# Reordering GpSimd, VectorE, ScalarE and TensorE work where attention hands over to the experts

## The diff under test

GpSimd clears CT (the token weights' table) and splits the low parts of the first two expert weight tiles after the mask of unit 19 of the last pass, and no longer after the sums of unit 15. Ahead of the first chunk, VectorE copies the first gates before it adds the last projected output. In the first chunk VectorE makes each tile's low part right after the tile's products, ahead of whatever else it does in that tile; the second batch's statistics are spread over tiles 0 and 1 and all that follows comes a tile later; ScalarE's square roots come a tile later, and its normalisation runs in four groups of two blocks (tiles 6 to 9) where there were two groups of four (tiles 5 and 6). The second batch's gates are transposed in tiles 16 and 17, not 15 and 16.

```diff
 # TensorE, first_chunk
-                    if j in (15, 16):
+                    if j in (16, 17):
                         pe.wait_ge(lg_read, 2)
-                        if j == 16:
+                        if j == 17:
                             pe.wait_ge(cbT_read, 3)
-                        transpose_gates(1, j - 15, spare)
+                        transpose_gates(1, j - 16, spare)
 # ScalarE
-                if not started and j == 1:
+                if not started and j == 2:
                     roots(NX + 2, HB, HB)
-                if not started and j == 4:
+                if not started and j == 5:
                     roots(NX + 3, HB, HB)
...
-                        if j in (5, 6):
-                            new_x_normalised(1, j - 5)
+                        if 6 <= j < 10:
+                            new_x_normalised(1, 2 * (j - 6), 2)
 # GpSimd, last attention pass
-                            if u == PU + 5:
+                            if u == PU + 9:
                                 pool.wait_ge(sel_ready, 1)
                                 pool.memset(CT[:].bitcast(F32), 0.0).then_inc(ct_zero, 1)
                                 expert_weights_low(0)
                                 expert_weights_low(1)
 # VectorE, ahead of the first chunk
+            gates_read(0, 0, PS[:, 5, :])
             add_out(B * G - 1, 1, 1)
-            gates_read(0, 0, PS[:, 5, :])
 # VectorE, first_chunk
                 for j in range(NT):
-                    hidden(j, j, FIRST_GATE_BANK[j], False)
                     if j == 1:
                         gates_read(0, 1, SD[:, 1, :])
-                    if j == 0:
-                        for half in range(2):
-                            attention_blocks(1, half)
+                    hidden(j, j, FIRST_GATE_BANK[j], False)
+                    hidden_low(j, j, False)
+                    if j in (0, 1):
+                        attention_blocks(1, j)
+                    if j == 1:
                         variances(1)
-                    if j == 1:
+                    if j == 2:
                         attention_factors(1)
-                    if j in (1, 2):
-                        new_x(1, j - 1)
-                    if j == 3:
+                    if j in (2, 3):
+                        new_x(1, j - 2)
+                    if j == 4:
                         new_x_stats(1)
-                    if j == 4:
+                    if j == 5:
                         new_x_factors(1)
                     if 7 <= j < 11:
                         transposed(NB // 2 + HB // 2 + j - 7, spare)
...
                         two_best(1)
                     if j == 14:
                         weigh(1)
-                    if j in (15, 16):
-                        gates_read(1, j - 15, spare)
-                    hidden_low(j, j, False)
+                    if j == 16:
+                        gates_read(1, 0, spare)
+                gates_read(1, 1, spare)
```

More of the change, by code:

```diff
@@ L805, in roots, with normalised @@
                 act.activation(std[:, t0:t0 + blocks], vareps[:, t0:t0 + blocks], ACT.Sqrt).then_inc(std_ready, 1)
-            def normalised(i, t0, src, dst, signal):
+            def normalised(i, t0, src, dst, signal, blocks=TPC):
                 act.wait_ge(ln_ready, i + 1)
-                for t in range(TPC):
+                for t in range(blocks):
                     b = t0 + t
@@ L903, in context_copied, with new_x_normalised @@
                 act.copy(CX[:, c % 2, :], CTX[c % 2]).then_inc(ctx_read, 1)
-            def new_x_normalised(b, half):
-                t0 = HB * b + TPC * half
-                normalised(NX + 2 * b + 1, t0, lambda t: X2[:, t0 + t, :], lambda t: yacc[:, t0 + t, :], xn_ready)
+            def new_x_normalised(b, block, blocks):
+                t0 = HB * b + block
+                normalised(NX + 2 * b + 1, t0, lambda t: X2[:, t0 + t, :], lambda t: yacc[:, t0 + t, :], xn_ready, blocks)
             def exponential(n, u):
@@ L939, in body @@
                             if u == 17:
-                                new_x_normalised(0, 0)
+                                new_x_normalised(0, 0, TPC)
                             if u == 18:
@@ L944, in body @@
                             if u == 19:
-                                new_x_normalised(0, 1)
+                                new_x_normalised(0, TPC, TPC)
             capped(0, 0)
```

## The computation

```python
logits = x @ router_weight.T
top_v, top_i = top_k(softmax(logits), 2); top_v /= top_v.sum()
for e in range(8):
    gate, up = split(x @ gate_up_proj[e].T)          # 176 wide each
    out += silu(gate) * up @ down_proj[e].T * combine[:, e:e + 1]
out += sigmoid(x @ shared_gate_w.T) * shared         # shared expert, 704 wide
x = x + layernorm(out)
```

## Where the time went without the edit

| | before |
|---|---|
| time, median of 3 (lowest to highest) | 1258.97 us (1258.82 to 1259.24) |
| the profiled execution: time; span | 1260.13 us; 1258.4 us |
| PE busy | 1196.9 us (95%) |
| DVE busy | 834.5 us (66%) |
| ACT busy | 768.7 us (61%) |
| POOL busy | 601.1 us (48%) |
| chain that ended last | PE 83%, DVE 5%, ACT 4%, issue 3%, POOL 3% |

### Its profile

How to read it: one execution, slowest core, us unless ns; L and a number is a source line. 1 busy time by engine, 2 the same in 40 slices (tenths; PEclk the granted TensorE clock), 3 DMA queues, 4 the chain that set the end, 5 groups by cost and what they waited for, 6 DMA issues and landing times.

```text
span 1258.4 us, 20883 instructions
## 1 busy us (share of the span) xinstructions
PE 1196.9 (95%) x6448; PEld 836.1 (66%) x6448; DVE 834.5 (66%) x1333; ACT 768.7 (61%) x992; POOL 601.1 (48%) x646
## 2 busy tenths in 40 slices
PE   5998999999999999999999999999788999999996
PEld 4764566666666666566665656666367878888885
DVE  7747678577685776857758577586867465454554
ACT  4465676676866767767677676777945534242333
POOL 2455665765756766567575675657613400000000
PEclk9998999999999999999999999999999999999998
DMA  4594332523415234252351423524102200000000
GB/s 163 229 291 114 94 84 60 144 51 93 98 48 138 50 92 110 51 123 50 92 125 46 113 63 80 134 48 122 39 34 75 77 1 18 1 17 0 0 17 17
DMA packets 56519, 100.68 MB, mean 80 GB/s; under 512 B 25449, under 2 KB 31977, under 8 KB 56073
## 3 DMA queue, kind: packets, MB, share of 16 engines
q1 hardware_dynamic: 56475, 100.14, 30.0%
HBM read 34.89 MB, written 14.81 MB: 39 GB/s over the span
## 4 chain that ended last, share of the span: by engine, by line
PE 83%; DVE 5%; ACT 4%; issue 3%; POOL 3%; DMA 1%; SPq 1%; ACTq 0%; POOLq 0%; DVEq 0%
PE PS L460 31%; PE PS L597 18%; PE PS L575 11%; PE PS L576 10%; PE PS L730 7%; PE PS L613 5%; ACT PR L913 1%; POOL sumf L1070 1%; ACT PR L889 1%; PE PS L717 1%; DVE yacc L1524 1%; POOL PR L1061 1%; DMA X<-in_x 1%; SPq L369 1%; DVE yacc L1526 1%
## 5 line engine op out<-in xcount | busy, mean ns | idle before, releaser
L889 ACT ACTIVATE PR<-PS 128x1024 f32<-128x1024 f32 (+1 forms) x320 | 300.0, 938 | 236.5 <-PE PS L576 235.6
L913 ACT ACTIVATE PR<-PR 128x1024 f32<-128x1024 f32 (+1 forms) x320 | 312.5, 977 | 0.0
L597 PE MATMUL PS<-PR,VS 128*64 128x512 f32 (+3 forms) x1536 | 283.3, 495 | 10.9 <-POOL PR L1061 10.7
L575 PE MATMUL PS<-QSa,KKa 128*128 128x512 f32 (+3 forms) x768 | 268.3, 361 | 6.5 <-ACT PR L889 6.5
L576 PE MATMUL PS<-QSb,KKb 68*128 68x512 f32 (+3 forms) x768 | 255.0, 348 | 0.0
L1061 POOL TENSOR_SCALAR_AFFINE_SELECT PR<-PR 128x256 f32<-128x256 f32 x256 | 119.3, 481 | 189.7 <-ACT PR L913 189.7
L597 PEld LDWEIGHTS PS<-PR,VS 128*64 128x64 f32 x1536 | 98.7, 137 | 160.2 <-issue 127.4
L575 PEld LDWEIGHTS PS<-QSa,KKa 128*128 128x128 f32 x768 | 146.5, 191 | 85.6 <-ACT PR L889 46.0
L460 PE MATMUL PS<-XTh,WF 128*128 (+1 forms) x528 | 179.6, 400 | 2.1 <-DVE yacc L1526 1.6
L1070 POOL TENSOR_TENSOR sumf<-sumf,PR 128x512 f32<-128x512 f32 x128 | 160.6, 1285 | 7.7 <-ACT PR L913 7.7
L576 PEld LDWEIGHTS PS<-QSb,KKb 68*128 68x128 f32 x768 | 146.7, 191 | 14.2
(11 more groups left out here) (151 smaller groups left out, 2090.9 us busy)
## 6 DMA issues: line engine op xcount, KB each, us to landing
QSa<-ST SPq DMA_DIRECT2D x256, 128.0 KB, 2.4
QSb<-ST SPq DMA_DIRECT2D x128, 128.0 KB, 2.4
KKa<-ks_scratch SPq DMA_DIRECT2D x64, 128.0 KB
WFr<-in_wf SPq DMA_DIRECT2D x17, 384.0 KB, 3.1
ks_scratch<-ST SPq DMA_DIRECT2D x6, 1024.0 KB, 4.0
v_scratch<-V SPq DMA_DIRECT2D x2, 2048.0 KB, 7.3
KKb<-ks_scratch SPq DMA_DIRECT2D x32, 128.0 KB
VS<-v_scratch SPq DMA_DIRECT2D x16, 256.0 KB, 3.0
```

What stands on the lines that cost most here:

```text
L575: pe.matmul(dst, KKa[b][:, keys], QSa[:, 2 * p + hh, q], start=True, stop=False)
L597: mm = pe.matmul(CTX[s0 // CH][DH * hh:DH * (hh + 1), s0 % CH:s0 % CH + w], VS[b][:, t, :], PR[:, u % NP, col:col + w], start=v in CHUNK_S ...
L889: act.activation(PR[:, u % NP, 0:w], SC[:, u % 2, 0:w], ACT.Tanh, scale=1.0 / (CAP * DH ** 0.5)).then_inc(tanh_done, 1)
L913: act.activation(PR[:, u % NP, 0:w], PR[:, u % NP, 0:w], ACT.Exp, scale=CAP).then_inc(exp_done, 1)
```

## Timing with the edit

Change in run time: +0.44%.

| | before | changed |
|---|---|---|
| time, median (lowest to highest), 7 runs each | 1258.82 us (1255.87 to 1260.34) | 1264.26 us (1260.98 to 1266.42) |
| ratio, 95% interval | | 1.0044 (1.0025 to 1.0063) |
| the profiled execution: time; span | 1260.13; 1258.4 us | 1261.36; 1259.6 us |

The account below looks back on a forecast made before the run. TensorE was taken to bound the kernel nearly everywhere, but not at the handover, where the change acts. Terms 2.3 + 1.0 + 0.3 - 1.9 = 1.7 us gained gave 1257.3 us, 1254.2 to 1260.2 in 8 of 10 cases.

Parts of the forecast that it names:

- the first gates: Ahead of the first chunk: the earlier copy of the first gates was counted as 0.3 us gained.
- tiles 0 to 6: First chunk, tiles held by VectorE and ScalarE: 1.0 us gained, after low parts first give back about half of 2 us.
- GpSimd's clearing and splits behind the last mask: Handover, unit 16's sums: about 2.9 us freed, not the whole 5.4; counted 2.3 us, as splits may collide with VectorE.
- smaller groups of norms and spread statistics: First chunk, ahead of tile 6's products: these take about 2 us off VectorE's 2.50 us wait and ScalarE's four norms.
- the give-back of a half: Early tiles of the first chunk: VectorE waits for ScalarE's high part, giving back about half of about 2 us.
- the second gates a tile later: End of the first chunk: next chunk's first products wait for the last gates' copy, then start slowly; together 1.9 us lost.
- the later copy: End of the first chunk: last copy of the gates, behind tile 16's low part, puts next chunk's first products 0.4 us later.
- the slow start: Next chunk's first matmuls: after a longer idle stretch they run slowly, as after tile 15's wait, costing about 1.5 us more.
- A copy 3 us late: End of the first chunk: last gates' copy 3 us later than placed shifts every later matmul; part of the 1262 us case.
- splits that cost VectorE what they freed: Behind the last mask: moved splits cost VectorE what they freed; named with the late copy for a slower kernel, 1262 us.

## Afterwards

### Why the forecast was wrong

Forecast was a gain of 1.7 us; the change costs 5.4 us (1.0044, 1.0025 to 1.0063). The main cause is the end of the experts' first chunk, which takes 4.8 us more, and beside it tiles 0 to 6, which take 3.0 us more; the part of the change that was to pay for it gains 2.7 us, as forecast.

**Right: GpSimd's clearing and splits behind the last mask, and the first gates.** The forecast said that GpSimd's sums of unit 16 would then start when the exponential ends, and counted 2.3 us, and 0.3 us for the first gates. The traces show 2.4 and 0.3 us. The kernel before with nothing but GpSimd's work moved took 0.9974 of the time (0.9956 to 0.9992).

**Wrong in sign: tiles 0 to 6.** The forecast counted 1.0 us gained: about 2 us from smaller groups of norms and spread statistics, half of it given back by low parts first. Measured is 3.0 us lost (32.06 to 35.05 us from tile 0's silu to tile 6's products). Two steps failed. One took VectorE's durations over from the old order into the new one. With low parts first VectorE waits for ScalarE's high part in each tile. ScalarE then casts the next weight tile, GpSimd splits it, and VectorE's other work, which used to be under way by then, now starts just at that moment. Three of its instructions were held up until GpSimd's was done (two took 1.80 and 1.82 us where 0.17 is usual; the third is one of four blocks of new x, which took 3.25 us where 1.67 is usual), against one before (1.77 us). With GpSimd clearing the low parts, so that it reads nothing, the stretch took 31.17 us in the new order and 30.46 in the old: 2.3 of the 3.0 us are collisions, and the order by itself costs 0.7 us. The other step is the give-back of a half. With the collisions gone, VectorE's waits ahead of the products of tiles 5 and 6 are 3.4 us shorter in the new order (0.71 us in all, for 1.60 and 2.50), but its new waits for the high part, 0.69 us in each of tiles 0 to 4, give 3.5 us back: all of it, not half. Where the 0.7 us lie beyond these waits, and how much of the 3.4 is owed to the smaller groups, no run shows.

The Trainium skill, "SBUF — State Buffer", section "Who interferes with whom", states that a VectorE instruction with two SBUF inputs contends with a GpSimd instruction that reads SBUF, not with one that only writes it, and that VectorE in a mode with two ports, which it says `tensor_scalar` can enter, contends with GpSimd. This case agrees: while GpSimd cleared (0.74 us from 949.08), tensor-by-tensor instructions took 0.17 us, and the tensor-by-scalar one that started at 949.56 took 0.28 us, to the end of the clearing. That it ran in such a mode no run shows.

**Undersized, and the main cause: the second gates a tile later.** The forecast had the mechanism: the next chunk's first products wait for the last copy of the gates, which now stands behind tile 16's low part, and then start slowly. It counted 0.4 us for the later copy and 1.5 us for the slow start, 1.9 in all; measured is 4.8 us. The copy is where most is missing: the next chunk's first matmul starts 22.4 us after tile 13's silu, where it was 19.4, so 3.0 us later and not 0.4. A copy 3 us late was one of two things that the forecast named for a slower kernel (chance 0.09); the other, splits that cost VectorE what they freed, did not happen. About 1.5 us of the 3.0 are the two best experts of the second batch, which now start behind tile 13's low part and run into a split of GpSimd's (1.79 us for an instruction of 0.17); the old order had a shorter collision there (1.05 us). With the gates put back in their old tiles these 1.5 us stayed. The forecast put this at nothing: it does not name it. About 0.45 us are TensorE's own work ahead of the last copy at the slow clock, for with TensorE kept busy the first matmul came 21.9 us after the silu. The last 1.1 us, where 0.4 was counted, are the copy's later place; no run divides them further. The slow start itself was well sized: from the first matmul to the next chunk's first silu it is 5.0 us where it was 3.2, 1.8 us more (the first twelve matmuls take 4.76 us where 2.79 is usual).

Two runs show it. With the second gates back in their old tiles the kernel took 1.0015 of the time before (1.0000 to 1.0029) where the whole change took 1.0044, and the end of the chunk, from tile 13's silu to the next chunk's first, fell from 27.4 to 24.9 us (22.6 before). With all of the change kept, and TensorE's waits filled with matmuls whose result nothing reads, it fell to 25.2 us: the granted clock, 0.50 to 0.60 there (it has two levels, 1.2 and 2.4 GHz, and 0.50 is the lower), stayed at 1.00, and the first twelve matmuls took 3.05 us. So of the 4.8 us about 2.2 are the clock and 2.6 the later start, 1.5 of these the two best experts. The two savings, 2.5 and 2.2 us, overlap and are not to be added, since with the gates back the next chunk's first twelve matmuls took 2.79 us as well.

**What moving the gates was worth.** It did remove what it aimed at: TensorE no longer stands idle for 2.0 us in tile 15. But that idle time was followed by work that was still to do (tile 16's gate product and two down products), which hid the copies of the gates. With this work done first, only tile 15's down product was left, which itself had to wait 2.1 us for its low part, and nothing covered the last copies. In the 9.0 us up to the next chunk's first matmul TensorE was busy for 4.7 us; before, it was busy for 6.8 of the last 8.8 us.

### What to carry to other kernels

A wait on a bounding engine is not lost time alone: ask what work stands behind it. If that work is all there is to cover the next chain of copies, doing it first only moves the wait to where nothing covers it, and a longer wait comes back at a slower clock. And when VectorE's instructions from SBUF to SBUF are shifted against GpSimd's, the durations of some shift too: look up what GpSimd runs at the new place before taking a duration from the old one.

### What was not expected of the hardware

An instruction of 0.17 us on eight elements a row takes 1.8 us when a split of GpSimd's (1.84 us) has begun 0.06 us before. It costs nearly the whole of the other's length, so in proportion the shortest VectorE instructions lose most. Not every VectorE instruction is held: statistics of four blocks that started at 936.07 us took 1.40 us beside a split from 936.24, as long as beside a mere clearing. And the loser may depend on a few hundredths of a microsecond: in the kernel before, a low part of tile 2 on VectorE that started at 955.25 us, 0.04 us behind a split's recorded start, took its usual 0.68 us, and the split took 2.42 us, not 1.84. It was the same with GpSimd's work moved alone, 0.03 us behind (0.69 and 2.43 us). What decides between these cases no run shows.
